# State recursion of a diagonal state-space layer: groups accumulated in PSUM by TensorE instead of carried by VectorE

### What is the reference?

```python
# x: (4, 2048, 256) f32; N = 64 states
E = exp(-(softplus(log_tau) * softplus(log_dt))[:, None] * t[None, :])   # (N, T)
K = mix @ E                                                             # (C, T)
y = irfft(rfft(u, 2*T) * rfft(K, 2*T))[..., :T] + D[None, :, None] * u
h = layernorm(x) * (1 + ca) + sa         # ahead of it, then a second layernorm gives u
x = x + swap(y)
# then layernorm, fc1, gelu, fc2, and a second branch of three matmuls and a tanh
```

### What was edited?

VectorE no longer carries the state. For group k the matmul now leaves both halves' states at their start in the PSUM tile: rows 0 to 63 are the last group's contribution plus the decay times the last state (a diagonal matrix `w_d` times the copy in SBUF), rows 64 to 127 the group's own first half. VectorE multiplies this PSUM tile by `mixw`; ScalarE copies rows 0 to 63 for the next group, and does so after the first norm of group t+2 rather than before it. A group takes twelve matmuls where it took four. TensorE's sweep is unrolled, and the setup of `w_0`, `w_d` replaces that of `d_g` and the zeroed state.

```diff
             def states_of(k, par):          # ScalarE
                 act.wait_ge(z_mm, k + 1)
-                if after(k - 2):
-                    act.wait_ge(y_mul, k - 1)
-                act.copy(st[bot, par, :, :], z_bank(par)[bot, :, :]).then_inc(st_done, 1)
+                act.copy(st[bot, par, :, :], z_bank(par)[top, :, :]).then_inc(st_done, 1)
...
             def step(t, par):               # ScalarE
-                if live(t - 2):
-                    half_states_of(t - 2, par)
                 if live(t + 2):
                     z_of(t + 2, par)
+                if live(t - 1) and not (isinstance(t, int) and t in (1, G)):
+                    states_of(t - 1, 1 - par)
                 if live(t):
                     zh_of(t, par)
...
             def rest_of(t, par):            # VectorE
-                    v.wait_ge(z_mm, t - 1)
-                    if after(t - 3):
-                        v.wait_ge(carried, t - 2)
-                        v.wait_ge(y_mul, t - 2)
-                    v.scalar_tensor_tensor(st[top, 1 - par, :, :], st[top, par, :, :], d_g[:, 0:1], z_bank(par)[top, :, :],
-                                           ALU.mult, ALU.add).then_inc(carried, 1)
...
-                    v.wait_ge(st_done, t - 1)
+                    v.wait_ge(z_mm, t - 1)
+                    if after(t - 3) and not (isinstance(t, int) and t == G + 1):
+                        v.wait_ge(st_done, t - 2)
...
-                    v.tensor_tensor(ym[:, par, :, :], st[:, par, :, :], over_batches(mixw[:, :]), ALU.mult) \
+                    v.tensor_tensor(ym[:, par, :, :], z_bank(par), over_batches(mixw[:, :]), ALU.mult) \
...
                 pe.wait_ge(zh_done, k + 1)  # TensorE, states_of
                 if after(k - 2):
+                    pe.wait_ge(y_mul, k - 1)
                     pe.wait_ge(st_done, k - 1)
-                    pe.wait_ge(carried, k - 1)
                 for b in range(B):
-                    last = mm(z_bank(par)[:, b, :], w_z[:, :], group(zh, k)[:, b, :], True, True)
+                    if isinstance(k, int) and k == 0:
+                        last = mm(z_bank(par)[:, b, :], w_0[:, :], group(zh, k)[top, b, :], True, True)
+                        continue
+                    alone = isinstance(k, int) and k == 1
+                    mm(z_bank(par)[top, b, :], w_z[:, top], group(zh, k - 1)[:, b, :], True, alone)
+                    if not alone:
+                        mm(z_bank(par)[top, b, :], w_d[bot, :], st[bot, 1 - par, b, :], False, True)
+                    last = mm(z_bank(par)[bot, b, :], w_z[top, bot], group(zh, k)[top, b, :], True, True)
                 last.then_inc(z_mm, 1)
```

More of the change, by code:

```diff
@@ L123, in adaln_block @@
         st = tile(early, "st", [P, 2, B, C], side="right")
+        w_d = tile(early, "w_d", [P, HALF], side="right")
         ym = tile(early, "ym", [P, 2, B, C], side="right")
@@ L126, in adaln_block @@
         w_z = tile(early, "w_z", [P, P], side="right")
+        w_0 = tile(early, "w_0", [HALF, P], side="right")
         e_y = tile(early, "e_y", [P, P], side="right")
-        d_g = tile(early, "d_g", [HALF, 1], side="right")
         kpad = tile(early, "kpad", [P, KB, P - 1], side="right")
@@ L204, in adaln_block @@
         z_done, za_done, h_done, zh_done = sem("z_done"), sem("za_done"), sem("h_done"), sem("zh_done")
-        z_mm, st_done, carried, y_mul, y_mm, y_added = sem("z_mm"), sem("st_done"), sem("carried"), sem("y_mul"), sem("y_mm"), sem("y_added")
+        z_mm, st_done, y_mul, y_mm, y_added = sem("z_mm"), sem("st_done"), sem("y_mul"), sem("y_mm"), sem("y_added")
         conv_mm, conv_added, p_added = sem("conv_mm"), sem("conv_added"), sem("p_added")
@@ L475, in _ @@
             alone(pool.memset(kpad[:, :, :], 0.0))
+            alone(pool.memset(w_0[:, 0:HALF], 0.0))
             alone(pool.memset(f_all[bot, :, :], 1.0))
-            alone(pool.memset(st[top, 0, :, :], 0.0))
             alone(pool.memset(gk[:, :, :], 0.0))
@@ L495, in step @@
                     pool.wait_ge(ve_both, t + 3)
+                    if isinstance(t, int) and t == G - 1:
+                        pool.wait_ge(zh_done, t - 1)
                     pool.tensor_tensor(rstd[:, par, kinds(t), :], ve[:, kinds(t), :], mhalf[:, kinds(t), :], ALU.pow) \
@@ L588, in z_of, with states_of @@
                 normed(z[:, par, :, :], group(h, k), 0, par, z_done)
-            def half_states_of(k, par):
+            def states_of(k, par):
                 act.wait_ge(z_mm, k + 1)
-                if after(k - 2):
-                    act.wait_ge(y_mul, k - 1)
-                act.copy(st[bot, par, :, :], z_bank(par)[bot, :, :]).then_inc(st_done, 1)
+                act.copy(st[bot, par, :, :], z_bank(par)[top, :, :]).then_inc(st_done, 1)
             def zh_of(k, par):
@@ L860, in _ @@
             v.wait_ge(wz_tr, 1)
-            v.tensor_copy(w_z[:, :], tr[:, 0, 0:P]).then_inc(wz_done, 1)
+            v.tensor_copy(w_z[:, :], tr[:, 0, 0:P])
+            v.tensor_copy(w_0[:, HALF:P], tr[top, 0, HALF:P]).then_inc(wz_done, 1)
             v.wait_ge(decay_done, 1)
             v.wait_ge(ident_set, 1)
-            v.tensor_copy(d_g[:, :], decay[top, 2, 1:2]).then_inc(dg_done, 1)
+            v.tensor_scalar(w_d[bot, :], ident[bot, bot], decay[bot, 2, 1:2], None, ALU.mult).then_inc(dg_done, 1)
             v.tensor_tensor(dcol[:, 0, :], dcol[:, 0, :], dcol[:, 1, :], ALU.mult).then_inc(k_step, 1)
@@ L1085, in _ @@
             step(1, 1)
-            sweep(pe, step, **dict(FIRST_STEPS, last=G))
+            for t in range(FIRST_STEPS["first"], G + 1):
+                step(t, t % 2)
             def transpose_weights(q):
```

### What does the profiler show before the change?

The page is one execution under the profiler, slowest core; times in us unless marked ns, Lnnn a source line. Parts: engine busy times, 40 slices in busy tenths (PEclk is TensorE's granted clock), DMA queues, the critical chain, the costliest instruction groups (busy, mean ns, idle before and its releaser), DMA issues.

```text
span 704.6 us, 11825 instructions
## 1 busy us (share of the span) xinstructions
PE 609.7 (87%) x4331; PEld 539.6 (77%) x4331; DVE 538.8 (76%) x753; ACT 335.2 (48%) x618; POOL 304.3 (43%) x185
## 2 busy tenths in 40 slices
PE   4575666568799579999999999999999999999983
PEld 0463544457688569899999899899899899999973
DVE  3578999996343356888888888878878878888864
ACT  0756665662010133635644645646546546456324
POOL 3557888870555511242432432532532433423333
PEclk9557888999899779999999999999999999999995
DMA  7639930000674400010201201201102201202101
GB/s 227 177 95 253 255 85 0 0 0 18 164 181 121 121 0 1 1 47 15 61 29 31 60 3 56 60 0 60 60 0 60 60 0 60 60 1 60 45 16 60
DMA packets 58166, 45.80 MB, mean 65 GB/s; under 512 B 24205, under 2 KB 55570, under 8 KB 58138
## 3 DMA queue, kind: packets, MB, share of 16 engines
q1 hardware_dynamic: 56778, 45.41, 23.2%
q10 hardware_dynamic: 1360, 0.01, 0.1%
HBM read 32.79 MB, written 12.61 MB: 64 GB/s over the span
## 4 chain that ended last, share of the span: by engine, by line
PE 68%; POOL 9%; DVE 9%; DMA 6%; issue 4%; ACT 2%; SPq 1%; DVEq 0%; POOLq 0%; ACTq 0%
PE ps L1003 37%; PE ps L1150 26%; PE ps L1128 4%; POOL z L488 4%; POOL h L502 3%; DMA toep<-toep_d 3%; POOL rstd L496 2%; DVE ps L726 1%; DVE ym L769 1%; DMA h<-in_L_attn_x_dram 1%; DVE bn L726 1%; DMA mod_d<-modr 1%; DVE nmr L763 1%; DMA sa_t<-mod_d 1%; DVE h L759 1%
## 5 line engine op out<-in xcount | busy, mean ns | idle before, releaser
L656 ACT ACTIVATE gel<-ps,fc1b_c 128x512 f32<-128x512 f32 x128 | 87.7, 685 | 191.8 <-PE ps L1003 145.6
L1150 PE MATMUL ps<-fc_hi,hid_hi 128*128 128x256 f32 x512 | 144.5, 282 | 0.1
L1150 PE MATMUL ps<-fc_hi,hid_lo 128*128 128x256 f32 x512 | 143.1, 280 | 0.0
L1150 PE MATMUL ps<-fc_lo,hid_hi 128*128 128x256 f32 x512 | 143.0, 279 | 0.0
L895 DVE TENSOR_TENSOR hid_lo<-gel,hid_hi 128x512 fp32r<-128x512 f32 x128 | 116.3, 908 | 4.4
L530 POOL TENSOR_TENSOR xr<-s,xr 128x1024 f32<-128x1024 f32 (+1 forms) x17 | 38.7, 2275 | 183.5 <-DVE s L947 183.5
L1003 PE MATMUL ps<-g_hi,fc_hi 128*128 128x512 f32 x256 | 103.5, 404 | 3.5 <-DVE g_lo L895 3.5
L1003 PE MATMUL ps<-g_hi,fc_lo 128*128 128x512 f32 x256 | 101.9, 398 | 0.0
L1003 PE MATMUL ps<-g_lo,fc_hi 128*128 128x512 f32 x256 | 101.8, 398 | 0.0
L1150 PEld LDWEIGHTS ps<-fc_hi,hid_hi 128*128 128x128 f32 x512 | 96.1, 188 | 4.1 <-DVE hid_lo L895 0.6
L1150 PEld LDWEIGHTS ps<-fc_lo,hid_hi 128*128 128x128 f32 x512 | 96.1, 188 | 3.8
(11 more groups left out here) (133 smaller groups left out, 1208.8 us busy)
## 6 DMA issues: line engine op xcount, KB each, us to landing
h<-in_L_attn_x_dram SPq DMA_DIRECT2D x16, 512.0 KB, 5.5
toep<-toep_d SPq DMA_DIRECT2D x32, 256.0 KB, 4.1
xr<-in_L_attn_x_dram SPq DMA_DIRECT2D x16, 512.0 KB, 4.6
out_dram<-tb SPq DMA_DIRECT2D x15, 512.0 KB, 3.2
toep_d<-kpad SPq DMA_DIRECT2D x2, 2048.0 KB, 12.3
w_raw<-in_L_attn_fc_w_dram SPq DMA_DIRECT2D x8, 256.0 KB, 4.1
wm<-in_L_wmod_dram SPq DMA_DIRECT2D x1, 1024.0 KB, 7.7
wm<-in_L_wmod_dram SPq DMA_DIRECT2D x1, 512.0 KB, 4.1
```

Source lines behind the costliest of these rows:

```text
L656: act.activation(gel[:, m % 2, :], f1[:, m % 2, :], ACT.Gelu, bias=fc1b_c[:, m:m + 1]).then_inc(gelu_done, 1)
L1150: last = pe.matmul(by_batch(acc)[:, b, :], g[:, ring, b * P:(b + 1) * P], w[:, m, :], start=m == 0 and n == 0 and b % 2 == 0, stop=m == MB ...
```

### How long did it take before?

| what | value |
|---|---|
| time, median of 3 runs | 707.66 us (707.29 to 708.73) |
| the profiled execution's own time | 706.33 us |
| its span | 704.6 us |
| busy PE / DVE / ACT / POOL | 609.7 / 538.8 / 335.2 / 304.3 us |
| from 100 to 120 us: busy PE / DVE / ACT / POOL | 11.36 / 19.83 / 14.55 / 16.70 of 20 us |
| granted TensorE clock, 100 to 120 us | 0.81 of full speed |

### What was predicted before the run?

VectorE bounds the stage before; afterwards a loop of copy, norm and matmuls, about 8.5 us a step. Added 13, 3.6 and 1 us, less an unsized part for overlap and clock, gave 719 us, range 702 to 728 us.

### Faster or slower?

Slower: a run takes 2.0% more time than it did.

The changed kernel takes 721.45 us (median of 4 runs, 720.35 to 723.17) against 707.47 us of the kernel before (median of 4): ratio 1.0198, 95% interval 1.0173 to 1.0223, or 14.0 us more. The profiled executions have spans of 719.7 and 704.6 us, 15.1 us apart.

A forecast was written before the change was run, and what follows sets the result against it.

The forecast's parts named there:

- a new ring between TensorE and ScalarE: State loop: ScalarE's copy, second norm and TensorE's matmuls in sequence, about 8.5 us a step against 7.5 us before.
- VectorE's relief: Loop stage: state update (1.27 us) and probably half of ym leave VectorE, freeing about 2.7 us a step.
- no sign of overlap: Group matmuls: pairs on opposite quarters priced without overlap, from 58.6 ns each in [rows 3]; twelve matmuls take 5.5 us.
- The forecast's rival: Group matmuls: opposite quarters overlap fully, matmuls about 3.7 us, loop 6.8 us, kernel 702 us; faster overall given 0.25.
- the 13 steps: State loop: steps of about 8.5 us instead of 7.5 us on average add 13 us.
- the longer last matmuls: Loop stage: the longer last matmuls add 3.6 us, so the Toeplitz stage starts later.
- the later copy: Loop stage: the later copy adds another 1 us before the Toeplitz stage.
- some overlap and a fuller clock: Loop stage: overlapping matmuls and a higher granted clock take back a part of the added time, size not given.

### Why it became slower, and where the prediction missed

**The main cause: a new ring between TensorE and ScalarE.** The forecast was that VectorE stops being the bound and that a loop replaces it: the copy of group k-1's state waits for that group's matmuls, the second norm of group k stands behind the copy in ScalarE's order, and group k's matmuls wait for the norm. That held. The changed kernel's step of 7.9 us is copy 1.0, norm 2.1 and matmuls 4.8 us in sequence, against 7.5 us on average before. With the copy moved behind the norm, and nothing else changed, a step fell to 6.7 us and the kernel to 705.86 us from 721.45, below the 707.98 us of the kernel before (ratio 0.9963, 0.9947 to 0.9979). So the order in which ScalarE took the change up cost 15.6 us. What is left of it is worth little in all, though the loop itself gains: its 13 steps, from group 2's second norm to group 15's, took 86.4 us with the copy moved, against 97.0 before and 103.6 in the changed kernel, but 3.0 us more ahead of the loop, 4.1 more behind it and 2.0 more in the Toeplitz stage than before take most of that back. The changed kernel also loses on two other accounts, below.

**VectorE's relief was sized rightly.** Forecast: 1.27 us for the state update and about half of the 2.55 to 2.77 us multiplication by mix, because one operand would come from PSUM. The multiplication from PSUM takes 1.21 us, and VectorE's busy time from 84 to 150 us fell from 65.31 to 42.28 us. It was worth nothing as long as the ring was longer. The Trainium skill, page "SBUF — State Buffer", section Who interferes with whom, says that a VectorE instruction with two SBUF inputs contends with a GpSimd instruction that reads SBUF, and one with at most one such input, outside the two-port modes, does not. The trace of the kernel before agrees: with both operands in SBUF the multiplication took 2.48 to 3.28 us in the steps in which GpSimd worked, and 1.21 us too once GpSimd's last instruction of the stage had ended at 157.88 us:

```profile
156.86 1.02 POOL L496 TENSOR_TENSOR rstd<-ve,mhalf 128x4 f32<-128x4 f32 x1 [2.58 <-DVE ve L721]
159.14 1.21 DVE L769 TENSOR_TENSOR ym<-st,mixw 128x1024 f32<-128x1024 f32 x1
```

So what the operand in PSUM bought is that GpSimd no longer slows the multiplication: at 117.48 us in the changed kernel it took 1.21 us beside a GpSimd instruction that ran from 115.96 to 118.32 us.

**The step that failed: "no sign of overlap".** The forecast priced twelve matmuls one after another, 5.5 us from the end of the norm to the copy, and a loop of 8.5 us, since the Toeplitz stage's pairs on opposite quarters took the same time for a column as full-height matmuls. Measured: 4.8 and 7.9 us. The pairs do overlap, fully: with the matmuls of one shape put together, the eight pairs of a group took as long as its eight single passes, 1.87 us for either eight, 3.74 us for all twelve matmuls. What the changed kernel pays on top, 0.88 us a group, is the going to and fro between the shapes, eight changes a group; with two instead of eight the kernel took 709.17 us. The forecast's rival, full overlap and 3.7 us, was right on the overlap and had no term for the changes of shape. The Trainium skill, page "TensorEngine Tiling (Array Packing)", section Key Properties, says that changing the tiling mode, not the tile alone, drains TensorE; the trace agrees, with about 0.15 us for each change. The Toeplitz stage was the wrong witness, and its mean of 58.6 ns was misread. Its first two records in the kernel before, and then its first four:

```profile
166.77 0.31 PE L1003 MATMUL ps<-zh,toep 64*64 64x64 f32 x2
```

```profile
166.77 0.42 PE L1003 MATMUL ps<-zh,toep 64*64 64x64 f32 x4
```

One record takes 0.28 to 0.30 us there, so two within 0.31 us started about 0.01 us apart: these pairs overlapped as well, and the 32 pairs of the 3.75 us followed each other about 0.11 us apart. But 0.11 us for a pair of 64 columns is half, not a quarter, of the 0.216 us for a pair of 256. So something other than the streaming of columns sets that time; what, was not tried.

**The other terms were off too, and the errors cancelled.** The forecast of 719 us took 13 us for the 13 steps, 3.6 for the longer last matmuls and 1 for the later copy, about 725 us in all, and let some overlap and a fuller clock take back 6 us that it did not work out. The traces have 6.5 us in the steps, 1.2 behind the last, 4.8 at the start, and 2.7 behind the first Toeplitz matmul, where the forecast had nothing. The time lies 2.5 us from the forecast by luck: a loop and an end of the stage priced too long made up for the start and for the stages behind, which were priced too short.

**The start: the clock.** The forecast saw a fuller clock as a gain, and in the loop it was one (0.86 to 1.00 from 84 to 150 us). But the change also made the first group's matmuls half as high, and the clock stayed at 0.50 (1.2 GHz) from 42 to 70 us; sixteen records of the times table (the table that the matmuls on `mixb` and `f_all` fill) took 7.19 us instead of 4.32. With the first group's matmuls on 128 rows again (zeros in the lower half) the clock rose between 48 and 50 us, the Toeplitz stage started 3.6 us earlier, and the kernel took 717.55 us.

**Still open.** The Toeplitz stage itself, from its first matmul to the first of fc1, lasted 85.2 us before and 87.0 in the changed kernel, with the same instructions; in the three variants 86.4 to 87.8. TensorE's waits for the Toeplitz blocks' transfers were 7.9 us before, 8.9 in the changed kernel and 7.5 to 8.8 in the variants, which is not the whole of it. Nor is the granted clock the whole: from the first to the last Toeplitz matmul it was 0.91 on average before and 0.89 in the changed kernel, but 0.91 too with the copy moved behind the norm, where this stretch took as long as in the changed kernel (75.8 and 75.7 us, against 73.8 before). What does it was not tried.

### What carries over to other kernels?

When work is taken off a full engine, write out the ring that the new producer and consumer form, with each engine's order of instructions in it: an instruction that waits for a recurrence should stand behind all work in its queue that the recurrence needs next. Where matmuls of differing array shapes alternate, try them shape by shape, with the accumulation's rules kept. And the price of an overlap should be read from the starts of single records and from rows of the same length, not from a group's mean over shorter ones.

### What did the hardware show that was not expected?

Two float32 matmuls of 256 columns on opposite 64 x 64 quarters started within 0.01 us of each other and ran side by side, into the same PSUM bank, a pair every 0.216 us as for single passes on 128 rows. Going from one array shape to another cost about 0.15 us. In the changed kernel the granted clock was 0.50 from 46 to 70 us, while TensorE was busy without a break, on 64\*128, 65\*128, 128\*64 and 64\*64 and from 65.9 us on 128\*128; it was 0.86 from 70 to 72 us. In the kernel before, which had the first group on 128\*128, it was 0.71 from 50 to 52 us and 1.00 from 52 to 56 us. With the matmuls of one shape put together it was 1.00 from 62 to 64 us, behind matmuls on 65\*128, 128\*64 and 64\*64, while the next matmul on 128\*128 began only at 64.76 us; so these rows do not say which shapes let it rise. In the changed kernel's loop, on a mixture of 128\*64, 64\*64 and 128\*128, it was 1.00 from 84 to 150 us.
